# Graph attention on one core: scanning two interleaved candidates a row instead of one, with other VectorE work between tree and scan

## The diff under test

The tree stops at two candidates a row. Both are turned, into a PSUM bank in which the two of a row stand side by side, and the scan runs over 256 elements instead of 128; the penalties are 0 at every second element, and the second element of each pair is the row's running maximum. The tile `row_peak` and the third operation of the tree are gone. The table of row facts is 384 wide instead of 256, and the result that is turned back lies in another bank. On VectorE the tree now stands ahead of the pad fill, with the node matrix between the two, so both lie between the tree and the scan.

```diff
-        m.row_table = nc.dram_tensor("row_table", (BLOCKS, 2 * 128), F32, kind="Internal").ap()
+        m.row_table = nc.dram_tensor("row_table", (BLOCKS, 3 * 128), F32, kind="Internal").ap()
...
-            m.peak = [chunk_sb(f"run_peak{u}", [128, 2, 129]) for u in range(RING)]
+            m.peak = [chunk_sb(f"run_peak{u}", [128, 2, 257]) for u in range(RING)]
...
-        row_facts = sb("row_facts", [BLOCKS, 2, 128])
+        row_facts = sb("row_facts", [BLOCKS, 3 * 128])
+        penalties, row_ends = row_facts[:, 0:256].rearrange("p (r k) -> p r k", k=2), row_facts[:, 256:384]
...
+                chain(v.memset(row_facts[:, 0:256], 0.0))
-                chain(v.tensor_scalar(row_facts[:, 0, :], m.keep[:, 0:128], -1.0, -LOWEST, ALU.add, ALU.mult))
+                chain(v.tensor_scalar(penalties[:, :, 0], m.keep[:, 0:128], -1.0, -LOWEST, ALU.add, ALU.mult))
...
-        row_peak = ring("row_peak", [128, CHANNELS])
         higher = ctx.enter_context(nc.sbuf_tensor("higher", [128, 6, FEATS, FEATS], F32))
-        row_facts = ring("row_facts_at", [128, 2, 128])
+        row_facts = ring("row_facts_at", [128, 3 * 128])
...
-        peak_t_ps = m.psum[3][:, 0:256].rearrange("p (k r) -> p k r", k=2)
-        back_ps = m.psum[3][:, 256:512]
+        peak_t_ps = m.psum[3].rearrange("p (h r k) -> p h r k", h=2, k=2)
+        back_ps = m.psum[7][:, 256:512]
...
                         pe.wait_ge(row_peaked, n + 1)
-                        at_least(pe, run_taken, n)
                         for h in range(2):
-                            last = t.transpose(peak_t_ps[:, h, :], row_peak[u][:, h * 128:(h + 1) * 128], m.ident[:, :])
+                            for k in range(2):
+                                last = t.transpose(peak_t_ps[:, h, :, k], higher[:, 4 + k, h * 8:(h + 1) * 8, :].rearrange("p i o -> p (i o)"), m.ident[:, :])
                         last.then_inc(peak_turned, 1)
                     weigh_for_vec(n1, u1, 0)
                     for i in range(1, NA - 1):
                         weigh_for_act(i)
                     if is_block(n):
                         pe.wait_ge(peak_run, 2 * n + 2)
+                        at_least(pe, run_taken, n)
                         for h in range(2):
-                            last = t.transpose(back_ps[:, h * 128:(h + 1) * 128], m.peak[u][:, h, 1:129], m.ident[:, :])
+                            last = t.transpose(back_ps[:, h * 128:(h + 1) * 128], m.peak[u][:, h, 2:257:2], m.ident[:, :])
                         last.then_inc(run_turned, 1)
...
                     times_source(n, u, 1)
+                    if is_block(n):
+
+                        dve.wait_ge(vec_made, 2 * (n + 1))
+                        dve.wait_ge(act_made, NA * (n + 1))
+                        at_least(dve, row_peaked, n)
+                        v.tensor_tensor(higher[:, 0:4, :, :], pair[u][:, 0:4, :, 0, :], pair[u][:, 4:8, :, 0, :], ALU.max).then_inc(halved, 1)
+
+                        dve.wait_ge(halved, n + 1)
+                        at_least(dve, peak_turned, n)
+                        v.tensor_tensor(higher[:, 4:6, :, :], higher[:, 0:2, :, :], higher[:, 2:4, :, :], ALU.max).then_inc(row_peaked, 1)
+                        dve.wait_ge(facts_in[u], 16 * q + 16)
+                        at_least(dve, summed, n - 2)
+                        v.tensor_tensor(same[u][:, :], row_facts[u][:, 256:384], m.own_end[:, bass.ds(n, 1)].broadcast_to([128, 128]), ALU.is_equal).then_inc(nodes_marked, 1)
...
                     if is_block(n2):
 
                         dve.wait_ge(runs_in[u2], 16 * q2 + 16)
...
                         dve.sem_inc(dve_passed, 1)
                         v.copy_predicated(runs[u2][:, 1:SLOTS, :], free[u2][:, :].unsqueeze(2).broadcast_to([128, SLOTS - 1, RECORD]),
                                           runs[u2][:, 0:1, :].broadcast_to([128, SLOTS - 1, RECORD])).then_inc(picked, 1)
...
-                    if is_block(n):
-
-                        dve.wait_ge(vec_made, 2 * (n + 1))
-                        dve.wait_ge(act_made, NA * (n + 1))
-                        at_least(dve, peak_turned, n - 2)
-                        at_least(dve, row_peaked, n)
-                        v.tensor_tensor(higher[:, 0:4, :, :], pair[u][:, 0:4, :, 0, :], pair[u][:, 4:8, :, 0, :], ALU.max).then_inc(halved, 1)
-
-                        dve.wait_ge(facts_in[u], 16 * q + 16)
-                        at_least(dve, summed, n - 2)
-                        v.tensor_tensor(same[u][:, :], row_facts[u][:, 1, :], m.own_end[:, bass.ds(n, 1)].broadcast_to([128, 128]), ALU.is_equal).then_inc(nodes_marked, 1)
-                        dve.wait_ge(halved, 2 * n + 1)
-                        v.tensor_tensor(higher[:, 4:6, :, :], higher[:, 0:2, :, :], higher[:, 2:4, :, :], ALU.max).then_inc(halved, 1)
-                        dve.wait_ge(halved, 2 * n + 2)
-                        v.tensor_tensor(row_peak[u][:, :].rearrange("p (i o) -> p i o", o=FEATS), higher[:, 4, :, :], higher[:, 5, :, :], ALU.max).then_inc(row_peaked, 1)
...
                         before = m.peak[(u - 1) % RING]
                         for h in range(2):
-                            v.tensor_tensor_scan(m.peak[u][:, h, 1:129], row_facts[u][:, 0, :], peak_t_ps[:, h, :],
-                                                 before[:, h, 128:129], ALU.add, ALU.max).then_inc(peak_run, 1)
+                            v.tensor_tensor_scan(m.peak[u][:, h, 1:257], row_facts[u][:, 0:256], peak_t_ps[:, h, :, :].rearrange("p r k -> p (r k)"),
+                                                 before[:, h, 256:257], ALU.add, ALU.max).then_inc(peak_run, 1)
                     weigh(1)
```

More of the change, by code:

```diff
@@ L351, in _ @@
                 for part in in_two(BLOCKS):
-                    sp.dma_start(m.row_table[part, :], row_facts[part, :, :].rearrange("p k r -> p (k r)")).then_inc(restart_out, 16)
+                    sp.dma_start(m.row_table[part, :], row_facts[part, :]).then_inc(restart_out, 16)
                 sp.wait_ge(restart_out, 32)
@@ L387, in _ @@
                     chain(nc.gpsimd.memset(m.coded[t][:, :, PIECES * FEATS:], 1.0))
-                chain(nc.gpsimd.memset(m.peak[RING - 1][:, :, 128:129], LOWEST))
+                chain(nc.gpsimd.memset(m.peak[RING - 1][:, :, 256:257], LOWEST))
                 chain(nc.gpsimd.iota(id_i[:, :], pattern=[[1, 1]], base=0, channel_multiplier=1))
@@ L478, in _ @@
                 nc.tensor.transpose(length_ps, length[:, :], m.ident[0:BLOCKS, 0:BLOCKS]).then_inc(rows_turned, 1)
-                nc.tensor.transpose(own_end_ps, row_facts[:, 1, :], m.ident[0:BLOCKS, 0:BLOCKS]).then_inc(rows_turned, 1)
+                nc.tensor.transpose(own_end_ps, row_ends, m.ident[0:BLOCKS, 0:BLOCKS]).then_inc(rows_turned, 1)
             @block.vector
@@ L588, in _ @@
                 chain(v.scalar_tensor_tensor(m.keep[:, 0:128], begin[:, :], float(EDGES), m.keep[:, 0:128], ALU.is_lt, ALU.mult))
-                chain(v.tensor_scalar(row_facts[:, 0, :], m.keep[:, 0:128], -1.0, -LOWEST, ALU.add, ALU.mult))
+                chain(v.tensor_scalar(penalties[:, :, 0], m.keep[:, 0:128], -1.0, -LOWEST, ALU.add, ALU.mult))
                 chain(v.tensor_tensor(upto[:, :], m.keep[:, 1:129], column_no[0:BLOCKS, :], ALU.mult))
                 chain(v.tensor_tensor(upto[:, :], column_no[0:BLOCKS, :], upto[:, :], ALU.subtract))
-                chain(v.tensor_tensor_scan(row_facts[:, 1, ::-1], m.keep[:, 1:129][:, ::-1], upto[:, ::-1], 127.0, ALU.mult, ALU.add))
+                chain(v.tensor_tensor_scan(row_ends[:, ::-1], m.keep[:, 1:129][:, ::-1], upto[:, ::-1], 127.0, ALU.mult, ALU.add))
                 v.tensor_scalar(beyond[:, :], begin[:, 0:1], -1.0, float(EDGES), ALU.mult, ALU.add).then_inc(begins_ready, 1)
@@ L598, in _ @@
                 v.tensor_tensor(length[:, 127:128], begin_next[:, :], begin[:, 127:128], ALU.subtract).then_inc(rows_ready, 1)
-                chain(v.tensor_tensor(first_end[:, :], row_no[:, 0:1], row_facts[:, 1, 0:1], ALU.add))
+                chain(v.tensor_tensor(first_end[:, :], row_no[:, 0:1], row_ends[:, 0:1], ALU.add))
                 chain(v.tensor_copy(m.first_end[0:BLOCKS, :], first_end[:, :]))
@@ L718, in step @@
                         at_least(sp, shifted, nn - 2)
-                        sp.dma_start(row_facts[un][:, :, :].rearrange("p k r -> p (k r)"),
+                        sp.dma_start(row_facts[un][:, :],
                                      m.row_table[bass.ds(nn, 1), :].rearrange("a w -> (a w)").partition_broadcast(128)).then_inc(facts_in[un], 16)
```

## The computation

```python
w_m = (efeat @ W_msg + b_msg).reshape(E, in_f, -1)
w_a = (efeat @ W_attn + b_attn).reshape(E, in_f, -1)
h_src = feat[src][:, :, None]
e1 = w_m * h_src
e2 = w_a * h_src
seg_max = jax.ops.segment_max(e2, dst, num_segments=N)
ex = jnp.exp(e2 - seg_max[dst])
denom = jax.ops.segment_sum(ex, dst, num_segments=N)
attn = ex / denom[dst]
ft = jax.ops.segment_sum(e1 * attn, dst, num_segments=N)
return ft.sum(axis=1)
```

## The kernel as it stood

| what | before |
| --- | --- |
| median of 3 runs | 2917.1 us (2914.09 to 2921.34) |
| profiled execution | 2920.56 us, span 2918.8 us |
| busy over the span | PE 83%, DVE 84%, ACT 71%, POOL 64% |
| 650 to 1250 us, gathers of later chunks run | PE 493.36, DVE 548.87, ACT 503.57, POOL 473.50 us busy of 600; PE clock 0.97 |
| 1400 to 1640 us, those gathers are done | PE 202.87, DVE 226.72, ACT 199.85, POOL 35.14 us busy of 240; PE clock 1.00 |

### One profiled run, no edit

The page is one execution under the profiler, slowest core; times in us unless marked ns, Lnnn a source line. Parts: engine busy times, 40 slices in busy tenths (PEclk is TensorE's granted clock), DMA queues, the critical chain, the costliest instruction groups (busy, mean ns, idle before and its releaser), DMA issues. The chain is left out here.

```text
span 2918.8 us, 39510 instructions
## 1 busy us (share of the span) xinstructions
PE 2409.1 (83%) x9246; PEld 1178.3 (40%) x9246; DVE 2464.5 (84%) x3377; ACT 2065.9 (71%) x5972; POOL 1861.4 (64%) x1772
## 2 busy tenths in 40 slices
PE   4488888888888878888888867999999479999991
PEld 3233433333333333334344444444444234444440
DVE  6589999988999989999999967888888558888884
ACT  3588888888888888888888744666666156666661
POOL 7777777777777777772111043777776267777743
PEclk7699999999999999999999966999999779999996
DMA  1233233333332333332222134444433033333320
GB/s 38 77 94 94 82 100 97 98 94 97 96 97 79 100 97 93 97 89 77 66 66 66 53 116 100 104 103 98 103 98 92 25 96 91 89 93 93 93 76 19
DMA packets 171077, 250.95 MB, mean 86 GB/s; under 512 B 48039, under 2 KB 119808, under 8 KB 170690
## 3 DMA queue, kind: packets, MB, share of 16 engines
q1 hardware_dynamic: 108376, 194.96, 20.3%
q0 software_dynamic: 62560, 54.61, 10.1%
HBM read 166.04 MB, written 83.27 MB: 85 GB/s over the span
## 5 line engine op out<-in xcount | busy, mean ns | idle before, releaser
L761 POOL DMA_INDIRECT record<-in_x,edge_in x757 | 876.8, 1158 | 230.7 <-issue 226.2
L1706 POOL DMA_INDIRECT got<-projected,message_at x720 | 695.4, 966 | 284.4 <-issue 218.5
L923 PE MATMUL banks<-pair,same_node 128*128 128x512 f32 x1722 | 818.7, 604 | 0.0
L828 ACT ACTIVATE pair<-banks,runs 128x32 f32<-128x32 f32 x3936 | 727.8, 336 | 70.5 <-PE banks L935 70.5
L1739 PE MATMUL banks<-hot,x_parts 128*128 128x512 bf16 x2808 | 660.4, 380 | 30.5 <-ACT hot L1773 28.8
L1011 DVE TENSOR_TENSOR pair<-banks,runs 128x1536 f32<-128x1536 f32 x246 | 430.4, 1749 | 5.9 <-PE banks L944 5.2
L1739 PEld LDWEIGHTS banks<-hot,x_parts 128*128 128x128 bf16 x2808 | 276.4, 102 | 382.1 <-issue 122.7
L923 PEld LDWEIGHTS banks<-pair,same_node 128*128 128x128 f32 x1722 | 324.0, 194 | 257.4 <-issue 247.1
L1769 ACT ACTIVATE distance<-layer_facts,minus_line 128x1024 bf16<-128x1024 f16 x312 | 341.0, 1140 | 27.2 <-DMA layer_facts<-fact_table 24.0
L1839 DVE SCALAR_TENSOR_TENSOR typed<-layer_facts,group_no,banks 128x512 f32<-128x512 uint8 x312 | 233.2, 747 | 137.0 <-PE banks L1747 129.4
L776 POOL DMA_INDIRECT runs<-records,facts x123 | 139.9, 1137 | 297.7 <-DVE pair L1011 268.0
(11 more groups left out here) (349 smaller groups left out, 2953.4 us busy)
## 6 DMA issues: line engine op xcount, KB each, us to landing
layer_facts<-fact_table SPq DMA_DIRECT2D x156, 512.0 KB, 3.7
row_sums<-stored SPq DMA_DIRECT2D x123, 256.0 KB, 2.0
records<-record SPq DMA_DIRECT2D x32, 816.0 KB, 4.6
row_facts_at<-row_table SPq DMA_DIRECT2D x123, 128.0 KB, 3.0
row_peaks<-run_rows SPq DMA_DIRECT2D x123, 128.0 KB, 2.8
record<-in_x,edge_in POOLq DMA_INDIRECT x806, 2.4
got<-projected,message_at POOLq DMA_INDIRECT x720, 2.5
edge_in<-in_edges SPq DMA_DIRECT2D x32, 216.0 KB, 4.2
```

The costliest lines, as they stand in the source:

```text
L761: pool.indirect_dma_start(m.record[t][:, c, X_AT:X_AT + FEATS], None, d.x, bass.IndirectOffsetOnAxis(m.edge_in[t][:, c, FEATS:FEATS + 1], ...
L828: last = a.activation(pair[u1][:, s, f, :, :].rearrange("p c o -> p (c o)"), made[:, (f - low) * 2 * FEATS:(f - low + 1) * 2 * FEATS], ACT ...
L923: last = t.matmul(sums_ps[:, :], same_first[v][:, :] if s == 0 else same[v][:, :], pair[v][:, s, :, :, :].rearrange("p i c o -> p (i c o)" ...
L1706: pool.indirect_dma_start(got[i][:, s, :], None, m.projected[k], bass.IndirectOffsetOnAxis(m.message_at[:, n, s:s + 1], 0)).then_inc(got_i ...
```

## On the chip

The edit cost 2.4% of the run time.

The changed kernel took 2988.51 us (median of 4 runs, 2984.75 to 2992.16) against 2918.98 us before (median of 4 runs, one more than in the table above): 1.024 times, 95% interval 1.0217 to 1.0263. That is 69.5 us more; the profiled span went from 2918.8 to 2983.0 us.

The account below looks back on a forecast made before the run. A closed circle of VectorE, ScalarE and TensorE was taken to bound blocks after the gathers, which pace earlier ones; 26 us in 32 late blocks plus 26 us in some 88 earlier, together 52, gave 2965 us, range 2930 to 2992.

Parts of the forecast that it names:

- closed circle: VectorE, ScalarE and TensorE handing work on from shift to shift; claimed to set a block's time, 12.22 us, after gathers.
- The circle's growth: Scans and transposes between shift and shift: 0.6 us plus 0.2 us, claimed to add 0.8 us a block.
- The 0.11 us for each extra transpose: Two more peak transposes on TensorE, about 0.11 us each, from 0.38 us for two; 0.2 us a block.
- The scan's size: VectorE's scan with doubled elements, claimed to grow from 0.47 to about 0.76 us, using maxima's fixed part near 0.17 us.
- The removed maximum (425 ns a block) and the moved pad fill: VectorE between shift and scan: saving at most 425 ns and moving the copy was claimed to buy only idle time.
- the stage with gathers: Blocks paced by GpSimd gathers at 13.0 us; circle grows to about 13.3, costing 0.3 us in some 88 blocks, 26 us.
- The last 30 blocks: Blocks after the gathers, from 1250 to 1640 us: 0.8 us more in each of 32 blocks, 26 us.
- The strongest rival: VectorE's 83 us wait for gathered rows vanishes, scans cost 0.5 us in 123 blocks: about 2896 us; chance of faster 0.10.

## Looking back

### Why the direction was right and the size too small

The main cause of the slowdown: the change lengthens a closed circle of engines that already set the time of a block. Shift on VectorE, exponentials and features on ScalarE, slot matmuls and transposes on TensorE, scan and back to the shift took 12.22 us; with the scans of 256 elements and four transposes they take 12.98, in every block once the gathers are done. With VectorE's old order put back and only the scan and the transposes changed, the kernel took 2987.51 us, as much as the changed kernel's 2988.51 and not the 2918.98 of the kernel before.

- The circle's growth was forecast as 0.8 us a block, 0.6 for the scans and 0.2 for the transposes. It measured 0.75: with the scans run over one candidate a row and the four transposes kept, a block at the end took 12.45 us, which leaves 0.53 us to the scans' second half and 0.22 to the two extra transposes. The 0.11 us for each extra transpose held, although half of the 0.38 us that it was drawn from is 0.19; in the trace before, the next matmul starts 0.22 us after the first of the two transposes. The scan's size was worked out with about 2.3 ns for an element; 464 ns at 128 elements became 731 ns at 256 (medians), 2.1 ns for each further one, while the maxima took 1.0 (682 and 425 ns for 512 and 256 elements). The Trainium skill, "DVE: opcode table, instruction layouts, handler registers and perf-mode slots", section 6, Datapath and trigger behaviour, says that the built-in scan runs at half throughput; the traces agree.
- The removed maximum (425 ns a block) and the moved pad fill were said to lie beside the circle. For the changed kernel that held: VectorE's idle time ahead of the scan grew from 0.63 to 1.05 us. For the kernel before it did not hold while gathers run: with only VectorE's order changed it took 2888.34 us against 2912.28, and VectorE waited 28.8 us for gathered rows and not 65.7 (100 to 1600 us). With the longer circle this gain is gone: with either order VectorE then waits less than 9 us.
- The step that was mis-sized is the stage with gathers, forecast at 0.3 us a block in 88 blocks, 26 us. It measured 0.48 us in 91 blocks, 44 us. The circle itself grew there to 12.98, 12.98 and about 13.46 us in turn, a mean of 13.14 and rather less than the 13.3 forecast. What the forecast left out is TensorE's clock: in 19 blocks it fell (granted clock 0.63 over 4.6 us of one of them) and the slot matmuls took about 1.7 us longer, 32 us, where the kernel before had 8 such blocks, 13 us at most, as its circle also stood waiting for gathers. With six extra matmuls a block in TensorE's idle time ahead of the slot matmuls, no such block was left, this stage took 13.08 us a block in place of 13.49, and the kernel 2947.51 us. That the stage was missed by only 18 us is luck in part: against the missing term stands the circle, forecast 0.16 us a block too long, 15 us.
- The last 30 blocks were forecast at 26 us (as 32 blocks of 0.8) and measured 22.

The sum over the attention layer, by the starts of the first and the last shift, is 1631.3 less 1567.4, 64 us. The circle gives 0.75 us in 122 blocks, 92; the clock 32 less up to 13, so 19 to 32. So about 47 to 60 us were given back. That figure is only the remainder, and no run shows it by itself; VectorE's wait for gathered rows, which fell from 83.0 to 26.1 us, is what it most likely consists of. The strongest rival, a faster kernel since this wait vanishes, was half real: the wait mostly vanished, but into a circle that had grown by more.

The 2988.5 us lie near the top of the range of 2930 to 2992; the middle, 2965, was 23.5 us low, and the clock's 19 to 32 us are, by this account, the main term that was missing.

### What to carry to other kernels

Where engines hand work round in a circle, add up the circle before counting any engine's busy time: an operation that is moved from an engine's slack onto the circle is paid in every turn, though fewer instructions are left. In these traces a scan paid about twice what a maximum paid for each further element (2.1 and 1.0 ns), so a maximum of 256 elements (425 ns) was cheaper than doubling two scans (2 x 267 ns) even before the transposes. Test the halves of such a change apart: here the order alone was a gain of 0.8%, hidden behind the other half's loss of 2.7%.

### What the runs showed that was not expected

TensorE's clock fell in the middle of a stage in which it was busy more than 80% of the time (489 of 600 us). In one block of the changed kernel, after 1.98 us of idle time, the granted clock over the next 4.6 us was 0.63, a mixture of 2.4 and 1.2 GHz, and then 1.00 again. Not each such idle time brings it: the kernel before idled 2.00 us at 912 us and ran on at full speed, and of the changed kernel's blocks with the feature copy some took 13.46 to 13.52 us without a fall. Why 19 blocks fell and not 8 is open. With six extra matmuls ahead of the slot matmuls 0.61 us of the idle time was left and no block fell; whether the shorter idle time or the added work did it, no run here separates. The Trainium skill, "TensorE: Matmul & The Clock Gate", Part 1, describes the throttled state as the default, which activity lifts. The run with the six extra matmuls agrees with it: more matmuls, and 41 us less time.

The gathers are no fixed pace either. Filling 600 us with 46 blocks they seemed to hold a block at 13.0 us, yet with only VectorE's new order the same gathers went through at 12.68 us a block, and with one candidate scanned at 12.76. From 650 to 1250 us GpSimd went from gather to gather in both orders, with no more than 0.3 us between two, so the gathers held the pace with the new order too; they had become shorter, 1122 ns in the mean for 1162. Why their length moves with VectorE's order no run here took apart.
